# Four groups of weighted-sum steps per block in a two-layer attention kernel, and another order of the last block

## What was changed

The lists that say behind which tile a step, a copy, a projection or a transpose stands get other numbers: four groups of steps per block (three, three, two and three steps) where there were six. In the last block the six sums d = 0 and 1 are made by GpSimd and d = 2 and 3 by VectorE; tiles 26 to 29 are added onto the sums of d = 3 and tile 30 onto their second half, tile 31 goes into the product with ones as it is, and the last steps run in the order 8, 10, 9.

```diff
@@ -655,15 +655,17 @@
 
 
         STEPS = -(-MT // 3)
-        STEPS_AFTER = {11: (0, 1), 17: (2, 3), 23: (4, 5), 29: (6, 7), MT + 3: (8, 9), MT + 7: (10,)}
+        STEPS_AFTER = {13: (0, 1, 2), 21: (3, 4, 5), 29: (6, 7), MT + 5: (8, 9, 10)}
+        BEFORE_LAST = {MT + 8: (8, 9, 10)}
+        LAST_STEPS_AFTER = {12: (0, 1), 17: (2, 3), 23: (4, 5), 29: (6, 7), MT - 1: (8, 10, 9)}
         AFTER_LAST_SUM = 4
-        AFTER_COPY = 9
-        AFTER_OUT, AFTER_NORM, AFTER_BACK, AFTER_ADD = 11, 12, 14, 15
-        AFTER_G, AFTER_G_BIAS = 20, 21
-        AFTER_PROJ, AFTER_HI = 24, (25, 26, 27, 28)
+        AFTER_COPY = 5
+        AFTER_OUT, AFTER_NORM, AFTER_BACK, AFTER_ADD = 13, 13, 21, 21
+        AFTER_G, AFTER_G_BIAS = 5, 5
+        AFTER_PROJ, AFTER_HI = 17, (17, 18, 19, 20)
         SLOTS = 4 * CHUNKS
         LEAD = 8
-        AFTER_NMAX, AFTER_ROW, AFTER_ROW_COPY = SLOTS - 1 - LEAD, 27, 27
+        AFTER_NMAX, AFTER_ROW, AFTER_ROW_COPY = SLOTS - 1 - LEAD, 29, 29
 
         def slot_after(g, t):
 
@@ -728,8 +730,8 @@
             pool.wait_ge(ones_set, 1)
 
 
-            for g in range(BLOCKS - 1):
-                for d in range(SIXES):
+            for g in range(BLOCKS):
+                for d in range(SIXES if g < BLOCKS - 1 else 2):
                     a, b, c = six(g, d)
                     n = SIXES * g + d
                     if g >= 1 and d < SIXES - 1:
@@ -798,6 +800,7 @@
 
                 tiles = range(3 * s, min(3 * s + 3, MT))
                 d, half = divmod(s - 2, 2)
+                last_step = s == (STEPS - 1 if g < BLOCKS - 1 else STEPS - 2)
                 pe.wait_ge(exp_done, MT * g + tiles[-1] + 1)
                 if s == 0:
                     pe.wait_ge(gt_ready, CHUNKS * (g // CHUNKS + 1))
@@ -808,8 +811,14 @@
                         pe.wait_ge(staged_ready, STAGED.index(8) + 1)
                 if s < 2:
                     z = prob[:, prob_slot(g, s), :]
+                elif g == BLOCKS - 1 and s == STEPS - 1:
+                    z = prob[:, prob_slot(g, MT - 1), :]
                 elif s < STEPS - 1:
-                    if half == 0:
+                    if g == BLOCKS - 1 and s == STEPS - 3:
+                        pe.wait_ge(six_added, SIXES * BLOCKS)
+                    elif g == BLOCKS - 1 and s == STEPS - 2:
+                        pe.wait_ge(last_added, BLOCKS)
+                    elif half == 0:
                         pe.wait_ge(six_added, SIXES * g + d + 1)
                     z = sums[:, d, half, :]
                 else:
@@ -818,9 +827,9 @@
                 for t in tiles:
                     nc.tensor.matmul(ps[CI * (t % 3):CI * (t % 3) + CI, SUMS, :],
                                      gt[:, g // CHUNKS, t, :], prob[:, prob_slot(g, t), :],
-                                     start=(t < 3), stop=(t >= MT - 3))
+                                     start=(t < 3), stop=(last_step or t == MT - 3))
                 nc.tensor.matmul(ps[KR:P, SUMS, :], ones[:], z,
-                                 start=(s == 0), stop=(s == STEPS - 1)).then_inc(pv_done, 1)
+                                 start=(s == 0), stop=last_step).then_inc(pv_done, 1)
 
             def project_out(f):
 
@@ -890,14 +899,10 @@
                     if g + 1 < BLOCKS and t == AFTER_ROW:
                         max_row(g + 1)
                     if g >= 1:
-                        for s in STEPS_AFTER.get(t + MT, ()):
+                        for s in (STEPS_AFTER if g < BLOCKS - 1 else BEFORE_LAST).get(t + MT, ()):
                             weighted_sum(g - 1, s)
-                    for s in STEPS_AFTER.get(t, ()):
+                    for s in (STEPS_AFTER if g < BLOCKS - 1 else LAST_STEPS_AFTER).get(t, ()):
                         weighted_sum(g, s)
-            for t in sorted(STEPS_AFTER):
-                if t >= MT:
-                    for s in STEPS_AFTER[t]:
-                        weighted_sum(BLOCKS - 1, s)
             project_out(BLOCKS - 1)
             transpose_back(BLOCKS - 1)
 
@@ -943,7 +948,7 @@
                     act.wait_ge(score_mm, MT * g + t + 1)
                     nc.scalar.activation(prob[:, prob_slot(g, t), :], ps[:, (MT * g + t) % SCORE_BANKS, :],
                                          ACT.Exp).then_inc(exp_done, 1)
-                    if g >= 1 and t == AFTER_COPY:
+                    if g >= 1 and t == (AFTER_COPY if g < BLOCKS - 1 else AFTER_COPY + 3):
                         copy_sums(g - 1)
                     if projected(g):
                         if t == AFTER_HI[0]:
@@ -1010,17 +1015,28 @@
 
                 g = BLOCKS - 1
                 a, b, c = six(g, d)
-                if d == 0:
-                    dve.wait_ge(six_added, SIXES * g)
-                if d < SIXES - 1:
-                    dve.wait_ge(pv_done, STEPS * (g - 1) + 2 * d + 4)
-                else:
-                    dve.wait_ge(last_added, g)
+                if d == 2:
+                    dve.wait_ge(six_added, SIXES * g + 2)
+                dve.wait_ge(pv_done, STEPS * (g - 1) + 2 * d + 4)
                 dve.wait_ge(exp_done, MT * g + 2 + 6 * d + 4)
                 nc.vector.tensor_tensor(sums[:, d], a, b, ALU.add).then_inc(four_added, 1)
                 dve.wait_ge(exp_done, MT * g + 2 + 6 * d + 6)
                 dve.wait_ge(four_added, SIXES * g + d + 1)
                 nc.vector.tensor_tensor(sums[:, d], sums[:, d], c, ALU.add).then_inc(six_added, 1)
+
+            def fold_rest():
+
+                g, d = BLOCKS - 1, SIXES - 2
+                for i in (6, 4):
+                    first = prob_slot(g, MT - i)
+                    dve.wait_ge(exp_done, MT * BLOCKS - i + 2)
+                    dve.wait_ge(six_added, SIXES * g + d + 1) if i == 6 else dve.wait_ge(four_added, SIXES * BLOCKS)
+                    nc.vector.tensor_tensor(sums[:, d], sums[:, d], prob[:, first:first + 2, :],
+                                            ALU.add).then_inc(four_added if i == 6 else six_added, 1)
+                dve.wait_ge(exp_done, MT * BLOCKS - 1)
+                dve.wait_ge(six_added, SIXES * BLOCKS)
+                nc.vector.tensor_tensor(sums[:, d, 1, :], sums[:, d, 1, :], prob[:, prob_slot(g, MT - 2), :],
+                                        ALU.add).then_inc(last_added, 1)
 
             def normalize(f):
 
@@ -1070,9 +1086,9 @@
                         add_g_bias(g_projected(g), ring_bank("g", g_projected(g)), 0)
                     if g + 1 < BLOCKS and t == AFTER_NMAX:
                         negated_maxima(g + 1)
-                    if g == BLOCKS - 1 and t % 6 == 1 and t >= 7:
+                    if g == BLOCKS - 1 and t % 6 == 1 and 19 <= t < MT - 1:
                         add_six((t - 7) // 6)
-            add_last(BLOCKS - 1)
+            fold_rest()
             normalize(BLOCKS - 1)
             add_x1(BLOCKS - 1)
 
```

## The computation

```python
g_x = _proj(x, Wg, bg).transpose(0, 2, 1)
theta_x = _proj(x, Wt, bt).transpose(0, 2, 1)
phi_x = _proj(x, Wp, bp)
f = jnp.einsum('bnd,bdm->bnm', theta_x, phi_x)
f_div_C = jax.nn.softmax(f, axis=-1)
y = jnp.einsum('bnm,bmd->bnd', f_div_C, g_x)
...
W_y = jnp.einsum('od,bdhw->bohw', Ww, y) + bw[None, :, None, None]
return W_y + x
```

## The kernel as it stood

| what | value |
|---|---|
| time, median of 3 runs | 705.32 us (705.14 to 705.91) |
| the profiled execution's own time, and its span | 706.16 us, 704.2 us |
| TensorE busy | 636.4 us (90% of the span) |
| VectorE, ScalarE, GpSimd busy | 502.4, 359.7, 480.3 us |
| one block in the middle, from the start of step 10 (469.62 us) to the next (498.93 us) | 29.3 us |
| last 15.0 and 24.2 us of the span: TensorE busy | 13.66 and 17.47 us |
| GpSimd additions of 128x1024, first and second of a six | 2395 and 2373 ns each, 75 of either |
| mean granted clock of TensorE, cores | 0.958 to 0.965 |

### Its profile

One profiled execution on the slowest core, in us unless ns is written; L12 is line 12 of the kernel. 1 busy time (PEld: TensorE's weight loads), 2 busy tenths in 40 slices (PEclk: granted clock), 3 DMA queues, 4 the chain that ended last, 5 costly groups with the idle time before them and its releaser, 6 DMA issues.

```text
span 704.2 us, 11218 instructions; the slowest of 8 cores (700.7 to 704.2 us)
## 1 busy us (share of the span) xinstructions
PE 636.4 (90%) x4224; PEld 345.2 (49%) x4224; DVE 502.4 (71%) x789; ACT 359.7 (51%) x656; POOL 480.3 (68%) x249
## 2 busy tenths in 40 slices
PE   3899697867699999999999999999999999999996
PEld 1235353536476554555455554555555555555432
DVE  3378878886888676676667676777777777777553
ACT  2141313027235756575665757565565665656663
POOL 4006555557845897979779797988778887788810
PEclk9999989898567999999999999999999999999999
DMA  8021100000000000000000000000000000000000
GB/s 200 3 70 37 35 2 1 2 1 1 0 1 1 0 9 1 9 0 8 1 8 1 8 9 1 8 1 9 0 8 8 1 8 0 9 8 1 7 8 8
DMA packets 4788, 8.80 MB, mean 12 GB/s; under 512 B 1024, under 2 KB 1408, under 8 KB 4736
## 3 DMA queue, kind: packets, MB, share of 16 engines
q1 hardware_dynamic: 3584, 6.97, 4.2%
q10 hardware_dynamic: 1152, 1.13, 0.7%
HBM read 5.99 MB, written 2.10 MB: 11 GB/s over the span
## 4 chain that ended last, share of the span: by engine, by line
PE 59%; ACT 10%; DVE 7%; issue 4%; POOL 3%; ACTq 0%; POOLq 0%; DVEq 0%
PE ps L819 21%; PE ps L873 17%; PE ps L784 13%; ACT prob L944 5%; POOL acc L486 3%; DVE tmax L992 3%; PE ps L831 2%; PE ps L63 2%; PE ps L840 1%; PE ps L72 1%; ACT ph L927 1%; DVE yn L1032 1%; ACT staged L104 1%; DVE av L378 1%; PE ps L793 1%
## 5 line engine op out<-in xcount | busy, mean ns | idle before, releaser
L992 DVE TENSOR_REDUCE tmax<-ps 128x1 f32<-128x512 f32 x512 | 323.7, 684 | 125.8 <-PE ps L784 122.5
L944 ACT ACTIVATE prob<-ps 128x512 f32<-128x512 f32 x512 | 270.4, 605 | 180.6 <-PE ps L873 178.2
L740 POOL TENSOR_TENSOR sums<-prob 128x1024 f32<-128x1024 f32 x75 | 179.6, 2395 | 62.9 <-ACT prob L944 62.4
L873 PE MATMUL ps<-th,ph 100*128 100x512 f32 x512 | 219.6, 434 | 2.8 <-ACT prob L944 2.8
L784 PE MATMUL ps<-ph,th 96*128 96x512 f32 x512 | 212.7, 420 | 8.6 <-DVE av L378 3.9
L743 POOL TENSOR_TENSOR sums<-sums,prob 128x1024 f32<-128x1024 f32 x75 | 178.0, 2373 | 23.6 <-ACT prob L944 15.6
L819 PE MATMUL ps<-prob,gt 128*32 128x512 f32 x1024 | 170.2, 598 | 2.1 <-DVE sum_last L1006 1.2
L873 PEld LDWEIGHTS ps<-th,ph 100*128 100x128 f32 x512 | 96.9, 191 | 109.2 <-issue 61.9
L822 PE MATMUL ps<-sums,ones 128*32 128x512 f32 x256 | 121.9, 598 | 0.0
L784 PEld LDWEIGHTS ps<-ph,th 96*128 96x128 f32 x512 | 101.5, 199 | 28.9 <-issue 7.9
L486 POOL TENSOR_TENSOR acc<-acc,av 128x512 f32<-128x512 f32 x56 | 71.2, 1271 | 12.7 <-DVE av L378 5.4
(11 more groups left out here) (75 smaller groups left out, 463.4 us busy)
## 6 DMA issues: line engine op xcount, KB each, us to landing
xw<-in_x SPq DMA_DIRECT2D x16, 297.0 KB, 4.9
out_dram<-osb SPq DMA_DIRECT2D x16, 128.0 KB, 2.2
headsum_sel<-in_headsum_sel ACTq DMA_DIRECT2D x1, 544.0 KB, 10.1
weights<-in_weights ACTq DMA_DIRECT2D x1, 256.0 KB, 3.5
w_proj<-in_w_proj ACTq DMA_DIRECT2D x1, 128.0 KB, 9.4
ident<-in_ident ACTq DMA_DIRECT2D x1, 64.0 KB, 10.7
bias_g<-in_bias_g ACTq DMA_DIRECT2D x1, 64.0 KB, 10.8
w_out<-in_w_out ACTq DMA_DIRECT2D x1, 32.5 KB, 10.3
```

Of the source, the lines that this page charges most:

```text
L740: nc.gpsimd.tensor_tensor(sums[:, d], a, b, ALU.add).then_inc(four_added, 1)
L873: nc.tensor.matmul(ps[:, n % SCORE_BANKS, :], ph[j][0:KR + ROWS, t * P:(t + 1) * P], th[j][0:KR + ROWS, cols], start=True, stop=True).then ...
L944: nc.scalar.activation(prob[:, prob_slot(g, t), :], ps[:, (MT * g + t) % SCORE_BANKS, :], ACT.Exp).then_inc(exp_done, 1)
L992: nc.vector.tensor_reduce(tmax[:, m % 2, k % 4, k // 4:k // 4 + 1], ps[:, ring_bank("slot", n), :], AX_X, ALU.max).then_inc(max_free, 1)
```

## On the chip

Change in run time: +1.2%.

| | before | after |
|---|---|---|
| time, median | 705.25 us (705.14 to 705.91, 4 runs) | 713.81 us (713.76 to 714.23, 4 runs) |
| ratio after / before | | 1.0121, 95% interval 1.0103 to 1.0138 |
| span of the profiled execution | 704.2 us (core 4) | 711.7 us (core 6) |
| VectorE busy | 502.4 us | 524.1 us |
| mean of VectorE's addition into sum_last | 682 ns | 2825 ns |

The change makes the kernel 1.2% slower. "Early" are the blocks in which projections for the second image are still made (to about 430 us), "late" those behind them.

A forecast was written before the change was run, and what follows sets the result against it. TensorE was taken as the bound in the blocks carrying most of the span. 705.3 us less 12.6 us (0.9 us over fourteen blocks) and 1.3 us in the last block gave 691.4 us; predicted 691.5 us, range 686 to 698.5 us.

The forecast's parts named there:

- its third step: Third step of the group at tile 5: can wait 0.2 us for GpSimd's last addition (2.37 us each) and sum_last.
- two round trips: Six groups become four per block: two fewer changes between products and 32-column passes, about 0.3 us each, 0.6 us saved.
- shorter waits of the transposes, the output product and the last step: TensorE's waits per block: 0.49 us at the transposes back vanishes; output product and last sum step, together about 0.25 us, shrink.
- 0.4 us of it was to be lost again: Per block, given back from the 1.3 us saved: score banks about 0.2 us, third step at tile 5 0.2 us.
- The other 0.2 us: Eight tiles between groups: exponentials (0.51 us against TensorE's 0.47 us) just fit three score banks, but not behind the copy.
- the 0.9 us of the sum: Net saving per block after about 0.4 us is given back; over fourteen blocks 12.6 us.
- About 1.3 us were forecast for it: Last block: folding the last tiles earlier saves about 1 us, one group less among the last forty tiles 0.3 us.
- The way to slower that was named: GpSimd's ten additions (24 us a block) end too late; TensorE waits 2.4 us in fourteen blocks, about 720 us; slower: 0.04.

## Review

### Why the prediction was wrong

The kernel was forecast at 691.5 us, with 4 chances in 100 of slower; it took 713.81 us, against 705.25 us before the change.

**The main cause.** sum_last, the sum of the last six tiles of probabilities, is made by a VectorE addition that reads two SBUF tensors, and the last step of the weighted sum needs it. This addition went from 0.68 us to 2.8 us in all fifteen blocks that still have it, since a GpSimd addition of 2.35 us that also reads SBUF started about 0.08 us ahead of it. The last step, now called right behind the two steps before it, makes TensorE wait: 2.2 us in a late block, and 1.2 us in an early one (early blocks are those in which projections for the second image are still made). With GpSimd made to wait for sum_last, and nothing else altered, the addition took 0.69 us, the wait in a late block 0.26 us and the kernel 685.59 us against 713.81 us. So the hold cost 28.2 us, and the rest of the change was worth 19.7 us against the 705.25 us before it. With the addition moved to GpSimd, where it takes 1.26 us, the kernel took 689.09 us. Both take the hold away in different ways, one by delaying GpSimd and one by giving it more work, so the cause is neither a late GpSimd nor a stretch too long for the banks.

On this the Trainium skill, page "SBUF — State Buffer", section "Who interferes with whom", says that a VectorE instruction with two SBUF inputs contends with a GpSimd instruction that reads SBUF, and that the order of issue decides which of the two is blocked. The traces agree on the order: started 0.06 to 0.11 us behind GpSimd, VectorE's addition took 2.8 us; started 0.44 us ahead of it, 0.68 us. They agree on the size within 0.13 us: 2.35 us of GpSimd and 0.68 us of the addition make 3.03 us from GpSimd's start, and VectorE ended 2.90 us behind that start. VectorE's reductions, whose input is in PSUM, were not lengthened (mean 0.68 us before and after the change).

**The step that failed.** The prediction said of the last group that its third step "can wait 0.2 us for GpSimd's last addition (2.37 us each) and sum_last". That is the wait with a sum_last of 0.68 us (0.26 us was measured where it took that long); with the sum_last of 2.8 us that the new order made, the wait was 2.2 us. The duration before the change held only because VectorE's addition started first. At that time a group of steps behind tile 3 kept ScalarE without scores, GpSimd waited 2.55 us for exponentials, and sum_last started in that gap, 0.45 us ahead of GpSimd's next addition. Without a group there the exponentials of the next block are ready when GpSimd ends, so it goes straight on, and the VectorE addition that it has just released comes second.

**What was right.** The change was expected to take 1.3 us out of a block, by two round trips between the products for scores and the 32-column passes of the weighted sum (0.3 us each) and by shorter waits of the transposes, the output product and the last step; 0.4 us of it was to be lost again: 28.4 us for a late block. Without the hold a late block took 28.36 us. The Trainium skill, page "TensorEngine Tiling (Array Packing)", section "Key Properties", says that changing the tiling mode drains TensorE; the traces show a cost of 0.3 us for a round trip, and not by themselves that it is a drain. Of the 0.4 us, the third step's 0.2 us was 0.26 us. The other 0.2 us, for score banks behind the copy of the sums, did not show: without the hold the products of that stretch started 0.235 us apart with no gap. Instead TensorE started the transposes of the row of maxima, now behind tile 29, 0.27 us late, which the prediction does not name. So the agreement of the sum is in part luck.

**Sized wrong in the sum.** All blocks were priced like a late one. Early blocks gained 1.9 us without the hold (31.9 to 30.0 us), about 1 us more than the 0.9 us of the sum. Over the seven early blocks that is about the distance from the forecast 691.4 us to the 685.59 us measured without the hold; which of the moved projections brings it was not tried.

**The last block.** About 1.3 us were forecast for it. With the last block alone changed, the time was 704.99 us against 705.25 us, not to be told from none. From the end of the last exponential to the end of VectorE's last addition it took 6.8 us and no longer 7.2 us, and a hold of the same kind, new at the entry to that block, made TensorE wait 0.9 us. What else is missing of the 1.3 us was not worked out.

**The way to slower that was named.** It was GpSimd's additions ending too late, a wait of one addition (2.4 us) in each block. The size of the wait was nearly that of the late blocks (2.2 us), but the reason was another: GpSimd's last addition ended 0.12 us before TensorE's last pass of the step before, and with an operation added to GpSimd's queue the wait fell to 0.67 us. That the time named for it, 720 us, is near the 713.81 us measured is luck.

**The clock.** Not forecast: two late blocks were 1.41 us longer still, since after the wait TensorE's granted clock was 0.54 and 0.50 for three us, its lower level of 1.2 GHz. The same order without the hold had no such block.

**The account.** From one sum_last to the next, the changed kernel against the one where GpSimd waits: six early distances, 31.4 and 30.0 us, 8.3 us; the one between, 30.54 and 29.08 us, 1.5 us; five late ones, 30.46 and 28.36 us, 10.5 us; two with the lower clock, 31.87 and 28.36 us, 7.0 us. Together 27.3 us of the 28.2 us.

### What to carry to other kernels

A duration read from a trace holds for the neighbours that the instruction had there. When a change makes another engine denser, look at each VectorE operation with two SBUF inputs and ask what GpSimd will be doing at that moment; one that is released by the end of a GpSimd operation meets the next one of GpSimd's queue and, if that one is ready too, loses, as in all fifteen blocks here, unless GpSimd is made to wait or does the work itself. Moving the waiting step away hides only part of it, since the held VectorE leaves its other work undone: with the last step in a group of its own, four tiles later, the kernel took 705.1 us against 685.59 us without the hold.

### What was not expected of the hardware

- VectorE's addition of 128x512 took 0.68 us when it started 0.43 to 0.45 us ahead of a GpSimd addition, and 2.79 to 2.86 us when the GpSimd addition had started 0.06 to 0.11 us earlier: half a microsecond of order is worth 2.1 us.
- GpSimd pays little in return: before the change its addition that started inside VectorE's took 2.46 to 2.48 us, and with the last step in a group of its own the addition that started 0.4 us before the held one ended took 2.57 to 2.63 us in late blocks, where 2.37 us is usual.
- A wait of TensorE of the same 2.2 us was followed by the 1.2 GHz level in two late blocks (granted clock 0.54 and 0.50 for three us) and by none in the others. Each of the eight cores had just two such long blocks (31.85 to 31.93 us from one sum_last to the next), the first of them where the late blocks begin. What tells them apart is open.
- Waiting on purpose paid: 0.81 us of idle GpSimd in a block took out waits of 1.2 to 2.3 us of TensorE.
